# A first stage with the normalisation on ScalarE, and a new order of work at the query blocks of attention

### What is the reference?

```python
h = layernorm(x)                              # no gain, no shift
q = rope((h @ Wq.T + bq).heads())             # 16 heads of 64
k = rope((h @ Wk.T + bk).heads())
v = (h @ Wv.T + bv).heads()
attn = softmax(einsum('bhsd,bhed->bhse', q, k) / 8)
x = x + einsum('bhse,bhed->bhsd', attn, v).merge() @ Wo.T + bo
y = layernorm(x)
for blk in range(3):                          # quantised 1024x1024 weights plus rank 32
    z = gelu(layernorm(qlora(y, 2 * blk)))
    y = qlora(z, 2 * blk + 1) + y
x = x + y
```

### What was edited?

In the first stage the normalisation goes from POOL (a subtraction and a multiplication) to ScalarE (a scale and a bias; VectorE makes the bias). The stage goes in steps of two tiles instead of four, with eight buffers for `x` instead of six and four banks for projections instead of two. The squares for the norms are taken of the keys and queries before their rotation, five of six on POOL, and their norms are taken in between. The rotation of the first pair's last keys goes to the start of the attention stage. In the attention stage each query block's projections start at its step 0 instead of 4, every 6 steps; the selection of the sums goes from step 2 to step 5, the reciprocals from steps 3 to 6 to steps 6 to 9. The eviction of `ps_o` has a signal of its own, and the one of `ps_d` another, which only the sums of step 1 and the selection wait for. Three rotations stand at other steps. Removed lines that are left out below stand in the listing above.

```diff
-NX = 6
+NX = 8
 NPB = 6
 
 
 
-SINGLE = [["L", "L", "L", "L"], ["NK0", "L", "L", "L"], ["NK1", "L", "L", "NQ"], ["BT", "L", "BB", "L"]]
+
+SINGLE = [["L", "L", "L", "L"], ["NK0", "L", "L", "NK1"], ["L", "L", "NQ", "BT"], ["BB", "L", "L", "L"]]
 
 
...
-        if p > 0 or q > 0:
-            uses.append((s0 + 2, 1, "SEL", 0))
         for b in range(5):
             if big:
                 kind, arg = big.pop(0)
-                uses.append((s0 + 4 + 6 * b, 5 if b < 4 else 4, kind, arg))
-            if b < 4:
-                kind = "L" if p == 7 else SINGLE[q][b]
-                uses.append((s0 + 9 + 6 * b, 1, kind, 0))
-                if p == 7 and q == 0 and b < 3:
-                    uses.append((s0 + 12 + 6 * b, 1, "L", 0))
+                uses.append((s0 + 6 * b, 5, kind, arg))
+            if b == 0:
+                if p > 0 or q > 0:
+                    uses.append((s0 + 5, 1, "SEL", 0))
+            else:
+                kind = "L" if p == 7 else SINGLE[q][b - 1]
+                uses.append((s0 + 5 + 6 * b, 3 if b == 4 and (p, q) != (7, 3) else 1, kind, 0))
+                if p == 7 and q == 0 and b < 4:
+                    uses.append((s0 + 8 + 6 * b, 1, "L", 0))
...
 
+                def ybank(u):
+
+                    tile = ps_x if u % 4 < 2 else ps_y
+                    return tile[:, (u % 2) * 512:(u % 2) * 512 + 512]
+
...
+                NR = {0: (0, 0), 1: (0, 2), 2: (64, 0), 3: (64, 2), 4: (0, 1), 5: (64, 1)}
...
...
+                    for r in range(5):
+
+                        g_.wait_ge(raw_done, r + 1)
+                        if r >= 2:
+                            g_.wait_ge(nm_done, r - 1)
+                        c0 = (r % 2) * 1024
+                        g_.tensor_tensor(sqb[:, c0:c0 + 1024], raw[:, c0:c0 + 1024],
+                                         raw[:, c0:c0 + 1024], ALU.mult).then_inc(sqg_done, 1)
+                    g_.dma_start(wqk[:, 2048:4096], wqk_in[1]).then_inc(wqk_ld[1], 16)
+                    g_.dma_start(wvb[:, 2048:4096], wv_in[1]).then_inc(wv_ld[1], 16)
                     g_.wait_ge(wqk_ld[1], 16)
                     g_.wait_ge(wv_ld[1], 16)
 
+                def norm1(t, r, u):
+
+                    row = NR[r][0]
+                    for j in range(2):
+                        ins = t.matmul(ybank(u)[row + 32 * j:row + 32 * j + 32, :], blk,
+                                       sqb[:, (r % 2) * 1024 + j * 512:
+                                           (r % 2) * 1024 + j * 512 + 512],
+                                       start=True, stop=True, tile_position=(0, row + 32 * j))
+                    ins.then_inc(aux_full, 1)
+
+
+                AFTER = {k: [] for k in range(18)}
+                for tb in range(8):
+                    first, second = 2 * tb + 3, 2 * tb + 4
+                    if tb == 7:
+                        first = second = 17
+                    AFTER[first] += [("K", tb)]
+                    AFTER[first] += [("V", 2 * tb)]
+                    AFTER[second] += [("V", 2 * tb + 1)] + ([("Q", tb)] if tb < 4 else [])
+                for k, r in ((8, 0), (9, 1), (12, 2), (13, 3), (16, 4)):
+                    AFTER[k] += [("N", r)]
+                AFTER[17] = [("K", 7), ("V", 14), ("V", 15), ("N", 5)]
+                order = []
+                for k in range(18):
+                    for item in AFTER[k]:
+                        order.append((k, item[0], item[1]))
+                assert len(order) == NFIRST - 2
...
+                        for (kind, arg) in AFTER[k]:
+                            if u == 0:
                                 t.wait_ge(wqk_ld[0], 16)
                                 t.wait_ge(wv_ld[0], 16)
-                            for (kind, arg) in FIRST[tb]:
-                                if u >= 2:
-                                    t.wait_ge(aux_free, u - 1)
+                            if u >= 4:
+                                t.wait_ge(aux_free, u - 3)
+                            if kind == "N":
+                                if arg == 5:
+                                    t.wait_ge(sqq_done, 1)
+                                else:
+                                    t.wait_ge(sqg_done, arg + 1)
+                                norm1(t, arg, u)
+                            else:
+                                if kind == "K":
+                                    t.wait_ge(x_t, 4 * (arg + 1))
                                 for m in range(16 if kind == "V" else 8):
-                                    proj_mm(t, 0, kind, arg, m, u)
-                                u += 1
-
-                    for i in range(3):
-                        t.wait_ge(sqq_done, 2 * (i + 1))
-                        t.wait_ge(aux_free, u - 1)
-                        norm_mm(t, u)
-                        u += 1
+                                    proj_mm(t, 0, kind, arg, m, u, ybank(u))
+                            u += 1
...
                 def p1_act(s):
...
                     s.wait_ge(c_cols, 48)
...
+                    for k in range(18):
+                        if k < 16:
+                            s.wait_ge(x_mv, k + 1)
+                            s.activation(lnv[:, 2 * k:2 * k + 2], mv[:, 4 * k:4 * k + 4].rearrange(
+                                "p (t k) -> p t k", k=2)[:, :, 1], AF.Ln, bias=cols[:, 96:97])
+                            s.drain()
+                            s.activation(rs[:, 2 * k:2 * k + 2], lnv[:, 2 * k:2 * k + 2],
+                                         AF.Exp, scale=-0.5).then_inc(x_rs, 1)
+                        if 1 <= k < 17:
+                            s.wait_ge(x_nb, k)
+                            for g in (2 * k - 2, 2 * k - 1):
+                                if g >= 4:
+                                    s.wait_ge(x_tp, g - 3)
+                                s.activation(xn[:, (g % 4) * 1024:(g % 4) * 1024 + 1024],
+                                             xt[:, (g % NX) * 1024:(g % NX) * 1024 + 1024],
+                                             AF.Identity, scale=rs[:, g:g + 1],
+                                             bias=nb[:, g:g + 1]).then_inc(x_nrm, 1)
+                        if k >= 2:
+                            for g in (2 * k - 4, 2 * k - 3):
+                                s.wait_ge(x_tp, g + 1)
+                                s.activation(XT3[:, :, g * 128:(g + 1) * 128],
+                                             tbank(g).rearrange("p (c t) -> p c t", c=NCH),
+                                             AF.Identity).then_inc(x_t, 1)
                     bound_bias(s, 0)
...
-                    def rope(kind, g, r, square):
+                    def shift(k):
+
+                        v.wait_ge(x_rs, k + 1)
+                        v.scalar_tensor_tensor(
+                            out=nb[:, 2 * k:2 * k + 2],
+                            in0=mv[:, 4 * k:4 * k + 4].rearrange(
+                                "p (t k) -> p t k", k=2)[:, :, 0],
+                            scalar=-1.0, in1=rs[:, 2 * k:2 * k + 2], op0=ALU.mult,
+                            op1=ALU.mult).then_inc(x_nb, 1)
+
+                    def norm1_max(r, u):
+                        row, col = NR[r]
+                        v.wait_ge(aux_full, u + 1)
+                        ins = v.reduce_max(mxs[row:row + 64, col:col + 1],
+                                           ybank(u)[row:row + 64, :], axis=AX.X)
+                        ins.then_inc(aux_free, 1)
+                        if r < 5:
+                            v.drain().then_inc(nm_done, 1)
+
+                    def evict(kind, arg, u):
+                        if kind == "V":
+                            evict_proj(v, 0, kind, arg, u, ybank(u))
+                        elif kind == "N":
+                            norm1_max(arg, u)
+                        else:
+                            r = RG[(kind, arg // 2)]
+                            if arg % 2 == 0 and r >= 2:
+                                v.wait_ge(sqg_done, r - 1)
+                            evict_raw(v, 0, kind, arg, u, r, ybank(u))
+
...
+                    for k in range(16):
+                        stats(k)
+                        if k >= 1:
+                            shift(k - 1)
+                        if k == 2:
...
-                        if it == 4:
+                        if k == 9:
                             v.wait_ge(c_rope, 32)
...
+                            rope("K", 0, 0)
+                            rope("Q", 0, 1)
+                        if k == 13:
+                            rope("K", 1, 2)
+                            rope("Q", 1, 3)
+                        for u, (ko, kind, arg) in enumerate(order):
+                            if ko + 2 == k:
+                                evict(kind, arg, u)
+                    shift(15)
+                    for u, (ko, kind, arg) in enumerate(order):
+                        if ko + 2 >= 16 and not (kind == "N" and arg == 5):
```

(142 more changed lines are left out.)

46 lines of the change are left out of this document (12 added, 34 removed).

### What does the profiler show before the change?

How to read it: one execution, slowest core, us unless ns; L and a number is a source line. 1 busy time by engine, 2 the same in 40 slices (tenths; PEclk the granted TensorE clock), 3 DMA queues, 4 the chain that set the end, 5 groups by cost and what they waited for, 6 DMA issues and landing times. The chain is left out here.

```text
span 2017.9 us, 32615 instructions; the slowest of 8 cores (2002.2 to 2017.9 us)
## 1 busy us (share of the span) xinstructions
PE 1694.8 (84%) x10714; PEld 628.7 (31%) x10850; DVE 887.7 (44%) x1384; ACT 1419.0 (70%) x1466; POOL 267.0 (13%) x193
## 2 busy tenths in 40 slices
PE   1555899899899989989999988787367899999899
PEld 1333223223223323323323322222133434434333
DVE  3453453553454455454345355433147232232533
ACT  1222899899889979889988889999324674674560
POOL 5883000000000000000000000000034000000700
PEclk9777999999999989999999999999689999999999
DMA  6531321321321321221222122142476010110413
GB/s 191 148 105 34 80 63 31 71 56 38 90 51 43 74 53 38 61 61 45 56 60 53 32 64 61 40 108 64 115 238 203 32 43 1 43 42 13 175 42 125
DMA packets 70333, 148.40 MB, mean 74 GB/s; under 512 B 8864, under 2 KB 29728, under 8 KB 69152
## 3 DMA queue, kind: packets, MB, share of 16 engines
q1 hardware_dynamic: 52640, 111.96, 17.3%
q0 software_dynamic: 17536, 34.36, 9.2%
HBM read 121.91 MB, written 33.55 MB: 77 GB/s over the span
## 5 line engine op out<-in xcount | busy, mean ns | idle before, releaser
L713 ACT ACTIVATE pp<-ps_s,biasM 128x1024 bf16<-128x1024 f32 x1024 | 1099.7, 1114 | 130.0 <-PE ps_s L607 103.1
L604 PE MATMUL ps_s<-qb,kb 64*128 64x512 bf16 x1024 | 398.0, 389 | 75.0 <-ACT pp L713 63.4
L607 PE MATMUL ps_s<-qb,kb 64*128 64x512 bf16 x1024 | 400.4, 391 | 0.0
L620 PE MATMUL ps_o<-pp,vb 128*64 128x512 bf16 x1024 | 323.5, 398 | 16.4 <-DVEq L737 14.4
L622 PE MATMUL ps_o<-pp,vb 128*64 128x512 bf16 x1024 | 323.9, 398 | 0.0
L227 PE MATMUL ps_x<-XT,wqk 128*128 128x512 bf16 x710 | 206.9, 400 | 26.7 <-DVE raw L246 16.6
L628 PE MATMUL ps_d<-pp,mats 128*32 128x512 bf16 x2048 | 208.0, 396 | 0.0
L604 PEld LDWEIGHTS ps_s<-qb,kb 64*128 64x128 bf16 x1024 | 94.8, 93 | 358.6 <-issue 358.5
L900 POOL DMA_DIRECT2D qc<-qwT_in x96 | 50.7, 529 | 1156.7 <-DVE tS L760 1089.4
L1153 PE MATMUL ps_m<-hT,wl 128*128 128x512 bf16 x751 | 182.5, 384 | 2.1 <-DVE ysq L1306 1.2
L1182 PE MATMUL ps_m<-wl,yb 128*128 128x512 bf16 x746 | 178.8, 380 | 1.3 <-issue 0.3
(11 more groups left out here) (110 smaller groups left out, 1706.3 us busy)
## 6 DMA issues: line engine op xcount, KB each, us to landing
sc<-sT_in SPq DMA_DIRECT2D x96, 256.0 KB
xt<-x_in SPq DMA_DIRECT2D x32, 512.0 KB, 4.0
swb<-raw SPq DMA_DIRECT2D x192, 64.0 KB, 2.0
qc<-qwT_in POOLq DMA_DIRECT2D x96, 128.0 KB, 4.0
w_bf<-wout SPq DMA_DIRECT2D x48, 256.0 KB, 3.7
wl<-w_bf POOLq DMA_DIRECT2D x6, 2048.0 KB, 8.7
yb<-x_in SPq DMA_DIRECT2D x16, 512.0 KB, 5.6
x2scr<-yb SPq DMA_DIRECT2D x16, 512.0 KB, 3.4
```

The costliest lines, as they stand in the source:

```text
L604: t.matmul(ps_s[:, o0:o0 + 512], kb[0:64, k0:k0 + 128], qb_[0:64, q0:q0 + 512], start=True, stop=True, tile_position=(0, 0))
L607: t.matmul(ps_s[:, o0 + 512:o0 + 1024], kb[64:128, k0:k0 + 128], qb_[64:128, q0:q0 + 512], start=True, stop=True, tile_position=(64, 0)).t ...
L620: t.matmul(ps_o[0:64, :], vb[:, v0:v0 + 64], pp[:, b0:b0 + 512], start=(kt == 0), stop=(kt == 31), tile_position=(0, 0))
L713: s.activation(pp[:, (j % NPB) * 1024:(j % NPB) * 1024 + 1024], ps_s[:, (j % 2) * 1024:(j % 2) * 1024 + 1024], AF.Exp, bias=biasM[:, p % 2 ...
```

### How fast was the old version?

| what | value |
| --- | --- |
| time, median of 3 runs | 2018.47 us (2016.99 to 2019.1) |
| profiled execution, its own time | 2019.66 us |
| its span on the slowest core | 2017.9 us (the cores: 2002.2 to 2017.9) |
| TensorE busy in the span | 1694.8 us, 84% |
| ScalarE busy | 1419.0 us, 70% |
| VectorE busy | 887.7 us, 44% |
| GpSimd (POOL) busy | 267.0 us, 13% |
| exponentials (L713), 1024 of them | 1099.7 us, with 130.0 us idle before them |
| first exponential starts | 194.26 us |

### Did it help?

Change in run time: -4.8%.

The changed kernel takes 1920.09 us (median of 4 runs, 1918.74 to 1924.14), against 2018.78 us for the kernel before on the same chip: a ratio of 0.9517, with a 95% interval of 0.9497 to 0.9538. That is 98.7 us less.

A forecast was written before the change was run, and what follows sets the result against it. The prediction took POOL to pace the first stage and ScalarE and TensorE to be nearly full in attention; 2018 us less 72 for the first stage and 35 for attention gave 1911 us, between 1878 and 1952.

The forecast's parts named there:

- 72 us off the first stage: First stage: normalisation moves from POOL to ScalarE, so the exponentials start near 120 us instead of 194, 72 us less.
- 35 off attention: Attention stage: moved rotation, values released before sums and projections in the first steps save about 35 us in all.
- a last stage that was said to stay: Last stage: stays as it is, with nothing taken off the forecast time.
- The estimate of ScalarE's work: First stage: ScalarE's two normalisations, copies of transposed tiles and small scale operations take 5.0 us for two tiles.
- The 18 us of the end: End of the first stage: the last projections and the bound take some 18 us before the exponentials start.
- 16 steps of 5 to 5.5 us: First stage: 16 steps at ScalarE's pace, with TensorE needing about as much, each 5 to 5.5 us.
- 12 us were put for the first loads: Start of the first stage: the first loads take some 12 us.
- the loads of x might hold the stage back: First stage: x loads, asked for twice as fast, may hold back some of the 72 us.
- 5 us for each of 7 pairs: Attention, block's end once per pair of heads: rotation behind the boundary, earlier values' release and first-step projections save about 5 us.
- The slow clock after a late block end: Attention, block's end: TensorE waits 2.33 us for the late eviction, then runs at half speed for a few us.
- The two signals and the first steps' projections: Attention: releasing values before sums and filling first steps with projections share, with the moved rotation, in saving 35 us.
- The feared delay of the scores in the first steps: Attention, part of the slower case (about 2025 us, chance 0.04): first-step projections delay scores 1.2 us in each of 28 blocks.

### Why the sum was near and both of its terms were wrong

The forecast was 1911 us, the result 1920.09. It was made of 72 us off the first stage and 35 off attention; measured were 35.5 and 60.5, with 4.1 in a last stage that was said to stay. The errors, 36.5 us too much and 25.5 plus 4.1 too little, mostly cancelled: that the sum came near is luck.

**The main cause of the gain: the rotations no longer wait for their data.** In the attention stage a rotation needs rows that a DMA swaps after the eviction of a projection. Before the change, five of six rotations stood 3 steps behind that eviction, some 3.5 us. On core 0 an eviction ended at 388.40 us, the four swaps were asked for from 388.94 to 391.42 us, and VectorE could start the rotation at 394.14 us, after standing idle for 3.87 us. Rows of the kernel before:

```profile
388.94 2.48 SPq L260 DMA_DIRECT2D swb<-raw  x4
...
393.66 0.40 PE L628 MATMUL ps_d<-pp,mats 128*32 128x512 bf16 x4
...
394.14 0.69 DVE L273 TENSOR_TENSOR swb<-swb,ropS 128x1024 bf16<-128x1024 bf16 x1 [3.87 <-DMA swb<-raw]
...
396.90 0.68 DVE L735 COPY oraw<-ps_o 128x512 f32<-128x512 f32 x1
```

Over some 980 us of attention VectorE stood so for 86.3 us, 31 times, up to 4.4 us each. Evictions that stand behind such a rotation in VectorE's program were late, and TensorE waited 32.7 us for banks and at blocks' ends. With the projections started earlier and the rotations moved, the distance is 6 to 11 steps by the plan, VectorE's wait is 4.1 us in all and TensorE's 0.3. With the rotations alone moved later in the old kernel, it took 1969.52 us against 2016.51, and attention fell by 50.0 us of the 60.5, which is about half of the whole gain.

The Trainium skill, page "DMA: Bandwidth & Descriptors", section "Anatomy of one DMA — SWDGE (gpsimd) path", puts a fixed cost of about 2.0 us on a DMA that GpSimd issues, most of it for the confirmation of the write. The swaps are issued by SyncE; the trace comes near that figure with 2.0 us from issue to landing for a swap of 64 KB (median), and no run here divides it.

**The first stage: the pace was right, its idle time was not foreseen.** The forecast took the first stage before to run at POOL's pace; POOL was busy there for 123 us with the normalisation, at 3854 ns a tile, and it waited another 37.1 us for scales. The estimate of ScalarE's work, 5.0 us for two tiles, was near: steps with no wait follow each other in 4.59 us (39.01 to 43.60 us). The 18 us of the end were 17.9. The step that failed is "16 steps of 5 to 5.5 us": it summed each engine's work and took the engines to overlap. On core 0 ScalarE waited 48.5 us for VectorE (45.1 for statistics, 3.4 for a bias), and the first exponential came at 158.66 us and not at 120. VectorE had stood still in its own order for a result of TensorE, mostly a projection, or for swapped rows, and the statistics that ScalarE needed next stood behind. With evictions and rotations one step later in that order, the first exponential came 26.7 us earlier still (median of the cores, 131.2 us); with only the swaps asked for earlier, 9.4 us. A smaller part is the start: 12 us were put for the first loads, and ScalarE waited until 16.24 us for a constant. That the loads of x might hold the stage back after that was not borne out: their queue waited 82.8 us for buffers.

**Attention: the right engine, part of the reason wrong, and three places left out.** The forecast saw VectorE late at one block's end per pair, blamed the rotation's place there, and took 5 us for each of 7 pairs. The size was not far off for that place: the steps behind it took 7.66 us (steps 4 to 6 of the next block), and 3.55 with the rotations alone moved later, so 4.1 us a pair. What was put at nothing are three other rotations, whose waits cost 0.6 to 1.3 us each at a projection further on, 3.0 us a pair together.

As for the reason: with that rotation put back at the block's end, but 7 steps behind its data, the changed kernel took 1920.96 us, so there the place costs nothing once the rows have come. With four rotations put back close behind their data, the changed kernel took 1939.0 us and its attention 19.7 us more, so a wait alone costs time. In the old plan the two were not tried apart, but its rows allow an estimate. Without its wait of 3.87 us, the rotation at 394.14 us and its square would have ended at 393.1 us, ahead of the block's last products (394.06), and the eviction would not have been late. On core 0 this comes out so in 4 of the 7 pairs; in the other 3, where VectorE waited only 1.3 to 1.6 us, rotation and square would still have ended some 1.4 us behind the products. So in the old plan the wait was the larger part, and the place had a share in some pairs.

**The slow clock after a late block end** was read rightly. The granted clock was 0.53 from 400 to 403.4 us, so near the 1.2 GHz level, after TensorE had stood almost idle from 396 to 398.4 us (busy for 0.14 us). The Trainium skill, page "TensorE: Matmul & The Clock Gate", section "What's actually happening", says that an idle array is clocked at 1.2 GHz and a busy one at 2.4; the trace agrees with its 0.53 and 1.00.

**The two signals and the first steps' projections.** Both were counted among the causes of the 35 us. With one signal for values and sums again, attention took 0.6 us more. The first steps' projections were not tried alone; what is left of attention's gain beside the later rotations is 10.5 us (60.5 less 50.0), and it is theirs and that of the other moves in the plan together. The feared delay of the scores in the first steps is not there in sum: steps 0 to 3 of a block are shorter, step 4 longer, and steps 0 to 4 take 5.6 to 5.7 us together, against 5.7 to 6.1 in the old plan with only the rotations later (core 0, means of pairs 1 to 6).

What stays open: how the 10.5 us divide; how the 35.5 us of the first stage divide among the normalisation on ScalarE, the steps of two tiles, the added buffers and banks and the earlier norms, none of which was put back alone; and the 4.1 us of the last stage, which are within what its cores differ by.

### What carries over to other kernels?

An instruction that waits made what stood behind it on its engine late (here an eviction, and TensorE's 2.33 us of waiting for it), so place it by the time its data needs (here 4.1 to 6.3 us from the end of an eviction to a rotation that had waited for its swapped rows), not by the steps it may follow. When an estimate of a stage adds up each engine's work, look for an engine that both consumes another's late result and produces the next step's first input; there the engines take turns, and one more step of distance for evictions and rotations was worth 26.7 us. A sum that comes out right is no proof of its terms: cut the result by stage before believing it.

### What was not expected of the hardware?

The normalisation of a 128x1024 tile from float32 to bfloat16 took POOL 3854 ns and ScalarE 1231 ns, POOL with a subtraction and a multiplication, ScalarE with a scale and a bias. The square of a 128x1024 tile in bfloat16 took POOL 1.90 us and VectorE 0.69 us.
